# A linear-attention block on one core: per-tile norm of batch 0, float32r bias rows, and four moves in the order of work

## The chip, the cores and the metric

One core of a Trainium2 chip runs the whole program. The metric is the device time of one execution in microseconds (us). Three runs of the kernel before gave 91.97, 92.13 and 92.44, a median of 92.13 us.

## What is computed

The reference is one conditioned linear-attention block on `x` (8 batches, 256 tokens, 256 features, float32, 16 heads of 16):

```python
xn = layer_norm(x, norm_g, norm_b)
q, k, v = xn @ Wq + bq, xn @ Wk + bk, xn @ Wv + bv      # split into heads
q = softmax(q, axis=-1)                                 # over a head's 16 features
k = softmax(k, axis=1)                                  # over the 256 tokens
ctx = einsum('bnhd,bnhl->bhdl', k, v)
y = einsum('bnhd,bhdl->bnhl', q, ctx).reshape(B, T, D)
scale, shift = split(silu(emb) @ emb_W + emb_b, 2)      # emb and gate are cond
h = layer_norm(y, sn_g, sn_b) * (1.0 + scale) + shift
return x + gate * (silu(h) @ out_W + out_b)
```

## The kernel before

The program is written out by hand for each engine: TensorE (PE), VectorE (DVE), ScalarE (ACT), GpSimd (POOL) and SyncE (SP) each have a block of their own with a fixed order of instructions, and semaphores tie them together. An engine that waits holds up everything behind the wait in its own block. The order of each block is the order of the calls at its end; nothing is planned by a program.

A batch is 256 tokens, held as T = 2 tiles of 128 tokens by 256 features; the features are C = 2 chunks of 128. `x_all` holds all batches and is overwritten by the output.

**Precision.** Products are made from float32r parts: a float32 value is split into a high part (`w_hi`, `xt_hi`, a float32r copy made by ACT) and a low part (`w_lo`, `xt_lo`, the difference, made by DVE). A projection is three products: high by high, high by low, low by high. Small products (bias rows, weight rows, embedding, context, attend) are plain float32; one such matmul is two instructions in the trace, a float32r matmul is one.

**Head of the program.** `keep_busy` (L223) runs float32 matmuls on a tile of ones. Since the norm's gain and offset are folded into the weights, each of Wq, Wk, Wv gets a row added to it: `row_bias` (L242) and `row_bias_k` (L246) start a PSUM group with bias / D, `row_weight` (L251) adds the offset's part from `coef` and the raw weight, and `weight_full` on DVE (L521) makes `w_f` = raw weight times gain plus that row. `bk_part` and `coef` are made by POOL (L1015, L1017), which has to wait for the small load `vec`. Batch 0's norm is: `stats_x(0)` on DVE (L502; `bn_stats`, `bn_aggr` and the eps add for both tiles), `power_x(0)` on POOL (L923, one power for both tiles), xhat on DVE (L661), `transpose_x(0)` on PE (L227), `hi_x(0)` on ACT and `split_x(0)` on DVE. For later batches ACT makes the moments (`moments_x`, L777) and POOL makes xhat (`normalise_x`, L934).

PE's order at the start is: `keep_busy(7)`, k's bias, k's row, transposes of batch 0, v's bias and row, k's high parts (`project_k0_hi`, L259), q's bias and row, k's low part (`project_k0_lo`, L273), the embedding product (L447), v of batch 0, transposes of batch 1, transposes of exp(k), q of batch 0, its context; then the loop over batches 1 to 6 (L456).

**Loads and stores.** SP issues x of batch 0, Wk, Wv, Wq, x of batch 1, the embedding weight, and after a wait x of batches 2 and 3, x of 4 to 7, the output weight and two broadcasts. ACT issues `vec` and `bqv_row` (the bias rows of q and v, one partition). At the end SP stores the batches 0 to 6 in order (L199 to L204): batches 0 to 4 wait for `res_done`, counted by POOL's `add_residual` (L980), batches 5 and 6 for `next_done`, counted by DVE's `finish_next` (L642). Batch 7 is stored in two tiles from ACT's queue (L918) after DVE's `finish_last` (L648). POOL adds the residuals of batches 2, 3 and 4 in one go at the end of its block (L1058).

Of the kernel before, what the change touches and what calls it, by code (L numbers as in the profile page):

```python
# [7 lines left out]
F32 = mybir.dt.float32  # L8

F32R = mybir.dt.float32r  # L10
# [9 lines left out]
def linear_attention_block(nc, x, cond, wq, wk, wv, emb_w, out_w, out_b, vectors, bqv, out):  # L20
# [16 lines left out]
    with ctx:  # L37
# [30 lines left out]
        inv_row = sb("inv_row", [1, P])  # L68
# [4 lines left out]
        bk_part = sb("bk_part", [P, C])  # L73
# [68 lines left out]
        coef_done, bk_done = sem("coef_done"), sem("bk_done")  # L142
# [39 lines left out]
        def _(sp):  # L182
# [5 lines left out]
            weight("v", wv)  # L188
            weight("q", wq)
            sp.dma_start(x_all[:, 1, :, :], x_dram[:, 1, :, :]).then_inc(x_in[1], 16)  # L190
# [8 lines left out]
            for b in range(L):  # L199
                if b < L - 2:  # L200
                    sp.wait_ge(res_done, b + 1)
                else:
                    sp.wait_ge(next_done, b - (L - 2) + 1)
                sp.dma_start(out_dram[:, b, :, :], x_all[:, b, :, :]).then_inc(stored, 16)  # L204
# [15 lines left out]
        def _(pe):  # L220
# [21 lines left out]
            def row_bias(k, dst):  # L242

                mm(dst, inv_row[:, :], bqv_row[:, k, :], start=True, stop=False)

            def row_bias_k():  # L246
                for c in range(C):
                    mm(ps_t[:, 0, c * P:(c + 1) * P], bk_part[:, c:c + 1].to_broadcast([P, P]),
                       ident[:, :], start=(c == 0), stop=False)

            def row_weight(n, dst):  # L251

                pe.wait_ge(w_in[n], 16)
                for c in range(C):
                    ins = mm(dst, coef[:, c:c + 1].to_broadcast([P, P]), w_raw[n][:, c, :],
                             start=False, stop=(c == C - 1))
                ins.then_inc(u_mm[n], 1)
# [170 lines left out]
            keep_busy(7)  # L428
            pe.wait_ge(bk_done, 1)
            pe.wait_ge(ident_done, 2)  # L430
            row_bias_k()
            pe.wait_ge(coef_done, 2)
            row_weight("k", ps_t[:, 0, :])
            transpose_x(0)
            pe.wait_ge(row_in, 16)
            pe.wait_ge(inv_done, 1)
            row_bias(1, ps_y[:, 0, 0:D])
            row_weight("v", ps_y[:, 0, 0:D])
            project_k0_hi()
            row_bias(0, ps_y[:, 1, 0:D])  # L440
            row_weight("q", ps_y[:, 1, 0:D])
            project_k0_lo()
# [58 lines left out]
        def _(dve):  # L501
            def stats_x(b):  # L502
# [6 lines left out]
                if b < 1:  # L509
                    dve.wait_ge(mv1_done, 2 * (b + 1))  # L510
                    dve.tensor_scalar(ve1[:, b, :], mv1[:, b, :, 1], EPS, None, ALU.add).then_inc(ve0_done, 1)
# [136 lines left out]
            def finish_last(t):  # L648
                dve.wait_ge(o_mm, L + t + 1)
                if t == 0:  # L650
# [3 lines left out]
            stats_x(0)  # L654
            dve.wait_ge(vec_in, 16)
            dve.wait_ge(tanh_c_done, 1)
            dve.scalar_tensor_tensor(out=silu_c2[:, :, :], in0=tanh_c[:, :, :], scalar=1.0, in1=cond_v,
                                     op0=ALU.add, op1=ALU.mult).then_inc(silu_c_done, 1)
            dve.wait_ge(rstd1_done, 1)
            for t in range(T):  # L660
                dve.tensor_scalar(xhat[:, t, :], x_all[:, 0, t, :], mv1[:, 0, t, 0:1], rstd1[:, 0, t:t + 1],  # L661
                                  ALU.subtract, ALU.mult).then_inc(xhat0_done, 1)
            weight_full("k", ps_t[:, 0, :])
            split_x(0)
            for c in range(C):
                dve.wait_ge(w_hi_done["k"], c + 1)
                dve.tensor_tensor(w_lo["k"][:, c, :], w_f["k"][:, c, :], w_hi["k"][:, c, :].bitcast(F32),
                                  ALU.subtract).then_inc(w_lo_done["k"], 1)
            weight_full("v", ps_y[:, 0, 0:D])
            stats_x(1)  # L670
            weight_full("q", ps_y[:, 1, 0:D])
            weight_lo("v")
            k_max(0)
# [71 lines left out]
        def _(act):  # L745
# [106 lines left out]
            nc.scalar.preload_act_table(ACT.Exp)  # L852
            act.wait_ge(vec_in, 16)
            nc.scalar.activation(tanh_c[:, :, :], cond_v, ACT.Tanh, scale=0.5).then_inc(tanh_c_done, 1)
            for c in range(C):
                act.wait_ge(w_f_done["k"], c + 1)
                nc.scalar.activation(w_hi["k"][:, c, :], w_f["k"][:, c, :], ACT.Identity).then_inc(w_hi_done["k"], 1)
                if c == 0:
                    hi_x(0)
# [223 lines left out]
```

## Time and profile before

| | us |
|---|---|
| median of three runs | 92.13 |
| the profiled execution's own time | 91.86 |
| its span, first to last instruction | 90.1 |
| PE busy | 85.0 |
| DVE busy | 69.5 |
| POOL busy | 64.5 |
| ACT busy | 56.4 |

The trace covers the span; the execution's own time is 1.76 us longer. Times in the rows are in us from the start of the span. Busy times of PE are modelled for matmuls that overlap, so the chain of work that ended last, in order of time, is the better guide to what a group of matmuls costs: it counts each group from the end of the one ahead of it to its own end.

### The profile page before, as it was taken

The page shows a single profiled execution, that of the slowest core. Times are in us where ns is not written, and L with a number is a line of the kernel's source. Part 1 is how long each engine was busy: PE and PEld are TensorE (multiplying, and loading weights), DVE is VectorE, ACT ScalarE, POOL GpSimd, SP SyncE. Part 2 cuts the span into 40 slices and gives each one's busy share as a digit, 9 for nine tenths or more (in the row PEclk, how much of TensorE's full clock was granted, in tenths as well). Part 3 has the DMA queues.
Part 4 walks back from the last instruction along what each step waited for, and adds up shares of the span by engine and source line. Part 5 has one row for each costly group of instructions (what it writes and reads, how often), then busy time and mean ns, then how long its engine had stood idle before and what let it go on. Part 6 is the DMA issues. An engine that isn't in the chain of part 4 may idle for free.

```text
span 90.1 us, 2073 instructions
## 1 busy us (share of the span) xinstructions
PE 85.0 (94%) x690; PEld 82.5 (91%) x690; DVE 69.5 (77%) x176; ACT 56.4 (63%) x156; POOL 64.5 (72%) x107
## 2 busy tenths in 40 slices
PE   5979999999999999999999999999999999999950
PEld 5957799999999999999999999999999988999940
DVE  0467889679997599899979969496959728999860
ACT  1405337928636979979897694938492679619500
POOL 6450084396999999899989989399939965687900
PEclk9999999999999999999999999999999999999998
DMA  2999997000000000000000000003000300000576
GB/s 42 317 354 358 362 422 305 0 7 0 0 4 0 11 0 4 0 0 0 0 7 0 0 0 0 0 0 116 7 0 0 116 4 4 7 0 0 198 287 213
DMA packets 4188, 7.09 MB, mean 79 GB/s; under 512 B 465, under 2 KB 1873, under 8 KB 4050
## 3 DMA queue, kind: packets, MB, share of 16 engines
q1 hardware_dynamic: 3744, 6.69, 20.6%
q10 hardware_dynamic: 434, 0.28, 1.0%
q8 instruction: 5, 0.08, 0.3%
q14 instruction: 5, 0.04, 0.1%
HBM read 4.87 MB, written 2.10 MB: 77 GB/s over the span
## 4 chain that ended last, share of the span: by engine, by line
PE 87%; DVE 5%; DMA 3%; POOL 1%; issue 1%; POOLq 0%
PE ps_y L382 9%; PE ps_y L369 7%; PE ps_v L299 6%; PE ps_v L303 6%; PE ps_v L301 6%; PE ps_q L303 5%; PE ps_q L299 5%; PE ps_q L301 5%; PE ps_x L351 4%; PE ps_x L238 4%; PE ps_t L339 4%; PE ps_k L289 4%; PE ps_k L292 4%; PE ps_k L290 4%; DMA x_all<-in_x 3%; PE ps_s L395 3%
## 5 line engine op out<-in xcount | busy, mean ns | idle before, releaser
L928 POOL TENSOR_TENSOR rstd<-ve,minus_half 128x2 f32<-128x2 f32 x8 | 5.6, 696 | 8.4 <-ACT nm L780 8.2
L976 POOL TENSOR_TENSOR x_all<-x_all,gob 128x512 f32<-128x512 f32 x8 | 10.3, 1282 | 0.6
L938 POOL TENSOR_SCALAR xhat<-x_all,rstd,nmr 128x256 f32<-128x256 f32 x14 | 8.4, 612 | 2.1 <-PE ps_x L238 1.9
L382 PE MATMUL ps_y<-ctx_bd,eq 128*128 128x136 f32 x64 | 8.8, 280 | 0.1
L505 DVE BATCH_NORM_STATS2 st<-x_all 128x6 f32<-128x256 f32 x16 | 5.9, 412 | 3.6 <-DMA x_all<-in_x 3.6
L517 DVE SCALAR_TENSOR_TENSOR xt_lo<-ps_x,xt_hi 128x512 fp32r<-128x512 f32 x8 | 5.5, 692 | 3.7 <-ACT xt_hi L750 3.7
L382 PEld LDWEIGHTS ps_y<-ctx_bd,eq 128*128 128x128 f32 x64 | 8.0, 190 | 0.3 <-issue 0.3
L965 POOL TENSOR_SCALAR yhat<-y,rstd,nmr 128x256 f32<-128x256 f32 x14 | 7.7, 556 | 0.7
L289 PE MATMUL ps_k<-xt_hi,wk_hi 128*128 128x256 f32 x28 | 7.9, 304 | 0.0
L544 DVE TENSOR_REDUCE qmax<-ps_q 128x32 f32<-128x512 f32 x8 | 5.4, 675 | 3.2 <-PE ps_q L303 3.2
L763 ACT ACTIVATE ek<-ps_k,nkmax 128x256 f32<-128x256 f32 x16 | 7.4, 478 | 0.6 <-DVE nkmax L534 0.6
L795 ACT ACTIVATE v_tok<-ps_v 128x512 f32<-128x512 f32 x8 | 4.8, 596 | 4.3 <-PE ps_v L303 4.3
L369 PE MATMUL ps_y<-v_tok,ek_tok 128*128 128x128 f32 x56 | 7.4, 275 | 0.0
L290 PE MATMUL ps_k<-xt_hi,wk_lo 128*128 128x256 f32 x28 | 7.3, 280 | 0.0
L954 POOL TENSOR_TENSOR rstd<-ve,minus_half 128x2 f32<-128x2 f32 x7 | 4.9, 705 | 3.0 <-ACT nm L788 2.9
L299 PE MATMUL ps_q<-wq_hi,xt_hi 128*128 128x256 f32 x32 | 7.0, 300 | 0.0
L299 PE MATMUL ps_v<-wv_hi,xt_hi 128*128 128x256 f32 x32 | 7.0, 298 | 0.0
L369 PEld LDWEIGHTS ps_y<-v_tok,ek_tok 128*128 128x128 f32 x56 | 6.8, 191 | 0.0
L983 POOL TENSOR_TENSOR x_all<-o_g,x_all 128x512 f32<-128x512 f32 x5 | 6.3, 1287 | 0.5 <-DVE o_g L604 0.5
L774 ACT ACTIVATE rec_mask<-head_mask,krec 128x8 f32<-128x8 f32 x16 | 4.0, 302 | 4.1 <-DVE krec L540 4.1
L303 PE MATMUL ps_v<-wv_lo,xt_hi 128*128 128x256 f32 x32 | 6.4, 281 | 0.0
L301 PE MATMUL ps_v<-wv_hi,xt_lo 128*128 128x256 f32 x32 | 6.4, 281 | 0.0
(181 smaller groups left out, 286.8 us busy)
## 6 DMA issues: line engine op xcount, KB each, us to landing
out<-x_all SPq DMA_DIRECT2D x7, 256.0 KB, 2.0
x_all<-in_x SPq DMA_DIRECT2D x1, 1024.0 KB, 8.0
gate_bc<-in_cond SPq DMA_DIRECT2D x1, 1024.0 KB, 9.8
x_all<-in_x SPq DMA_DIRECT2D x2, 256.0 KB, 3.3
emb_sb<-in_emb_W SPq DMA_DIRECT2D x1, 512.0 KB, 4.7
x_all<-in_x SPq DMA_DIRECT2D x1, 512.0 KB, 5.7
wk_raw<-in_Wk SPq DMA_DIRECT2D x1, 256.0 KB, 3.0
wv_raw<-in_Wv SPq DMA_DIRECT2D x1, 256.0 KB, 3.5
```

The costliest lines, as they stand in the source:

```text
L289: mm(ps_k[:, h, :], w_hi["k"][:, c, cols], xt_hi[:, par, c, :], start=(c == 0), stop=False)
L290: mm(ps_k[:, h, :], w_lo["k"][:, c, cols], xt_hi[:, par, c, :], start=False, stop=False)
L299: mm(dst, hi(c), w_hi[n][:, c, :], start=(c == 0), stop=False)
L301: mm(dst, lo(c), w_hi[n][:, c, :], start=False, stop=False)
L303: ins = mm(dst, hi(c), w_lo[n][:, c, :], start=False, stop=(c == C - 1))
L369: ins = mm(dst[:, h, :], ek_tok[:, t, cols], v_tok[:, t, cols], start=(t == 0), stop=(t == T - 1))
L382: ins = mm(ps_y[:, t, h * HC * W:(h + 1) * HC * W], eq[:, b % 2, h, t * P:(t + 1) * P], ctx_bd[:, h, :, :], start=True, stop=True)
L763: nc.scalar.activation(ek[:, h, :], ps_k[:, h, :], ACT.Exp, bias=nkmax[:, h:h + 1], accum_out=ksum[:, h:h + 1]).then_inc(ek_done, 1)
L938: ins = nc.gpsimd.tensor_scalar(xhat[:, t, :], x_all[:, b, t, :], rstd1[:, b, t:t + 1], nmr1[:, b, t:t + 1], ALU.mult, ALU.add)
L965: nc.gpsimd.tensor_scalar(yhat[:, t, :], y[:, b % 2, t, :], rstd2[:, b % 2, t:t + 1], nmr2[:, b % 2, t:t + 1], ALU.mult, ALU.add).then_inc ...
L976: nc.gpsimd.tensor_tensor(x_all[:, b, :, :], x_all[:, b, :, :], gob[:, :].unsqueeze(1).to_broadcast([P, T, D]), ALU.add).then_inc(xres_don ...
L983: nc.gpsimd.tensor_tensor(x_all[:, b, :, :], o_g[:, b % 4, :, :], x_all[:, b, :, :], ALU.add).then_inc(res_done, 1)
```

## The change

Batch 0's statistics, eps add, power and xhat go tile by tile (`stats_x0`, `power_x0`). The bias rows become float32r, split into a high part (made by ACT) and a low part (DVE for k, POOL for q and v); q's and v's bias rows follow their weight rows instead of leading them, and k's bias row moves behind the transposes of batch 0. `keep_busy` runs 8 products instead of 7. x of batch 1 is loaded ahead of Wq; its statistics stand on DVE right behind batch 0's xhat, and its moments on ACT ahead of the high part of Wv. On ACT the split of batch 0's xhat stands ahead of both high parts of Wk, and batch 0's exp(k) ahead of the high part of Wq. On DVE `silu_c2` moves behind k's low part, and the order around `k_max(0)` changes. On PE k's low part runs ahead of q's weight row. SP stores batch 5 ahead of batch 4.

```diff
@@ -65,12 +65,16 @@
-        inv_row = sb("inv_row", [1, P])
+        inv_row = sb("inv_row", [1, P], F32R)
+        bqv_hi = sb("bqv_hi", [1, 2, D], F32R)
+        bqv_lo = sb("bqv_lo", [1, 2, D], F32R)
-        bk_part = sb("bk_part", [P, C])
+        ident_r = sb("ident_r", [P, P], F32R)
+        bk_hi = sb("bk_hi", [P, C], F32R)
+        bk_lo = sb("bk_lo", [P, C], F32R)
...
@@ -186,8 +192,8 @@
             sp.dma_start(x_all[:, 0, :, :], x_dram[:, 0, :, :]).then_inc(x_in[0], 16)
             weight("k", wk)
             weight("v", wv)
+            sp.dma_start(x_all[:, 1, :, :], x_dram[:, 1, :, :]).then_inc(x_in[1], 16)
             weight("q", wq)
-            sp.dma_start(x_all[:, 1, :, :], x_dram[:, 1, :, :]).then_inc(x_in[1], 16)
             sp.dma_start(emb_sb[:, :, :], emb_w.rearrange("(c p) n -> p c n", p=P)).then_inc(emb_in, 16)
             sp.wait_ge(w_in["k"], 16)
             sp.dma_start(x_all[:, 2:4, :, :], x_dram[:, 2:4, :, :]).then_inc(x_in[2], 16)
@@ -196,7 +202,7 @@
             sp.dma_start(gate_bc[:, :, :].rearrange("p b d -> p (b d)"),
                          cond.rearrange("b d -> (b d)").partition_broadcast(P)).then_inc(gate_in, 16)
             sp.dma_start(outb_bc[:, :], out_b.partition_broadcast(P)).then_inc(gate_in, 16)
-            for b in range(L):
+            for b in (0, 1, 2, 3, L - 2, L - 3, L - 1):
                 if b < L - 2:
                     sp.wait_ge(res_done, b + 1)
                 else:
@@ -239,22 +245,29 @@
                                                   xhat[:, t, c * P:(c + 1) * P], ident[:, :])
                 ins.then_inc(xt_mm, 1)
-            def row_bias(k, dst):
-
-                mm(dst, inv_row[:, :], bqv_row[:, k, :], start=True, stop=False)
-
-            def row_bias_k():
-                for c in range(C):
-                    mm(ps_t[:, 0, c * P:(c + 1) * P], bk_part[:, c:c + 1].to_broadcast([P, P]),
-                       ident[:, :], start=(c == 0), stop=False)
-
             def row_weight(n, dst):
                 pe.wait_ge(w_in[n], 16)
                 for c in range(C):
-                    ins = mm(dst, coef[:, c:c + 1].to_broadcast([P, P]), w_raw[n][:, c, :],
+                    mm(dst, coef[:, c:c + 1].to_broadcast([P, P]), w_raw[n][:, c, :], start=(c == 0), stop=False)
+
+            def row_bias(n, k, dst):
+
+                pe.wait_ge(row_in, 16)
+                pe.wait_ge(inv_done, 1)
+                pe.wait_ge(bqv_lo_done, 1)
+                mm(dst, inv_row[:, :], bqv_hi[:, k, :], start=False, stop=False)
+                mm(dst, inv_row[:, :], bqv_lo[:, k, :], start=False, stop=True).then_inc(u_mm[n], 1)
+
+            def row_bias_k(dst):
+                pe.wait_ge(ident_r_done, 1)
+                pe.wait_ge(bk_lo_done, 1)
+                for c in range(C):
+                    cols = slice(c * P, (c + 1) * P)
+                    mm(dst[:, cols], bk_hi[:, c:c + 1].to_broadcast([P, P]), ident_r[:, :], start=False, stop=False)
+                    ins = mm(dst[:, cols], bk_lo[:, c:c + 1].to_broadcast([P, P]), ident_r[:, :],
                              start=False, stop=(c == C - 1))
-                ins.then_inc(u_mm[n], 1)
+                ins.then_inc(u_mm["k"], 1)
             def project_k0_hi():
@@ -425,21 +438,18 @@
                             lambda c: s_lo[:, L, c, toks], L).then_inc(o_mm, 1)
             pe.wait_ge(ones_done, 1)
-            keep_busy(7)
-            pe.wait_ge(bk_done, 1)
-            pe.wait_ge(ident_done, 2)
-            row_bias_k()
+            keep_busy(8)
             pe.wait_ge(coef_done, 2)
             row_weight("k", ps_t[:, 0, :])
+            pe.wait_ge(ident_done, 2)
             transpose_x(0)
-            pe.wait_ge(row_in, 16)
-            pe.wait_ge(inv_done, 1)
-            row_bias(1, ps_y[:, 0, 0:D])
+            row_bias_k(ps_t[:, 0, :])
             row_weight("v", ps_y[:, 0, 0:D])
+            row_bias("v", 1, ps_y[:, 0, 0:D])
             project_k0_hi()
-            row_bias(0, ps_y[:, 1, 0:D])
+            project_k0_lo()
             row_weight("q", ps_y[:, 1, 0:D])
-            project_k0_lo()
+            row_bias("q", 0, ps_y[:, 1, 0:D])
             pe.wait_ge(silu_c_done, 1)
             pe.wait_ge(emb_in, 16)
             for j in range(2 * C):
@@ -506,9 +516,15 @@
                 dve.wait_ge(st1_done, 2 * (b + 1))
                 for t in range(T):
                     dve.bn_aggr(mv1[:, b, t, :], st1[:, b, t, :]).then_inc(mv1_done, 1)
-                if b < 1:
-                    dve.wait_ge(mv1_done, 2 * (b + 1))
-                    dve.tensor_scalar(ve1[:, b, :], mv1[:, b, :, 1], EPS, None, ALU.add).then_inc(ve0_done, 1)
+
+            def stats_x0(t):
+
+                dve.wait_ge(x_in[0], 16)
+                dve.bn_stats(st1[:, 0, t, :], x_all[:, 0, t, :]).then_inc(st1_done, 1)
+                dve.wait_ge(st1_done, t + 1)
+                dve.bn_aggr(mv1[:, 0, t, :], st1[:, 0, t, :]).then_inc(mv1_done, 1)
+                dve.wait_ge(mv1_done, t + 1)
+                dve.tensor_scalar(ve1[:, 0, t:t + 1], mv1[:, 0, t, 1:2], EPS, None, ALU.add).then_inc(ve0_done, 1)
             def split_x(b):
                 dve.wait_ge(xt_hi_done, b + 1)
@@ -651,26 +667,29 @@
                     dve.wait_ge(xres_done, B)
                 dve.tensor_tensor(x_all[:, L, t, :], out_last[t], x_all[:, L, t, :], ALU.add).then_inc(last_done, 1)
-            stats_x(0)
-            dve.wait_ge(vec_in, 16)
-            dve.wait_ge(tanh_c_done, 1)
-            dve.scalar_tensor_tensor(out=silu_c2[:, :, :], in0=tanh_c[:, :, :], scalar=1.0, in1=cond_v,
-                                     op0=ALU.add, op1=ALU.mult).then_inc(silu_c_done, 1)
-            dve.wait_ge(rstd1_done, 1)
             for t in range(T):
+                stats_x0(t)
+            dve.wait_ge(bk_hi_done, 1)
+            dve.scalar_tensor_tensor(out=bk_lo[:, :], in0=bk_v, scalar=1.0 / D, in1=bk_hi[:, :].bitcast(F32),
+                                     op0=ALU.mult, op1=ALU.subtract).then_inc(bk_lo_done, 1)
+            for t in range(T):
+                dve.wait_ge(rstd1_done, t + 1)
                 dve.tensor_scalar(xhat[:, t, :], x_all[:, 0, t, :], mv1[:, 0, t, 0:1], rstd1[:, 0, t:t + 1],
                                   ALU.subtract, ALU.mult).then_inc(xhat0_done, 1)
+            stats_x(1)
             weight_full("k", ps_t[:, 0, :])
             split_x(0)
             for c in range(C):
                 dve.wait_ge(w_hi_done["k"], c + 1)
                 dve.tensor_tensor(w_lo["k"][:, c, :], w_f["k"][:, c, :], w_hi["k"][:, c, :].bitcast(F32),
                                   ALU.subtract).then_inc(w_lo_done["k"], 1)
+            dve.wait_ge(tanh_c_done, 1)
+            dve.scalar_tensor_tensor(out=silu_c2[:, :, :], in0=tanh_c[:, :, :], scalar=1.0, in1=cond_v,
+                                     op0=ALU.add, op1=ALU.mult).then_inc(silu_c_done, 1)
             weight_full("v", ps_y[:, 0, 0:D])
-            stats_x(1)
+            k_max(0)
+            weight_lo("v")
             weight_full("q", ps_y[:, 1, 0:D])
-            weight_lo("v")
-            k_max(0)
             weight_lo("q")
             stats_x(2)
             stats_x(3)
@@ -850,18 +869,22 @@
             act.dma_start(bqv_row[:, :, :], bqv).then_inc(row_in, 16)
             nc.scalar.preload_act_table(ACT.Exp)
+            act.wait_ge(ident_done, 2)
+            nc.scalar.activation(ident_r[:, :], ident[:, :], ACT.Identity).then_inc(ident_r_done, 1)
             act.wait_ge(vec_in, 16)
+            nc.scalar.activation(bk_hi[:, :], bk_v, ACT.Identity, scale=1.0 / D).then_inc(bk_hi_done, 1)
             nc.scalar.activation(tanh_c[:, :, :], cond_v, ACT.Tanh, scale=0.5).then_inc(tanh_c_done, 1)
+            act.wait_ge(row_in, 16)
+            nc.scalar.activation(bqv_hi[:, :, :], bqv_row[:, :, :], ACT.Identity).then_inc(bqv_hi_done, 1)
+            hi_x(0)
             for c in range(C):
                 act.wait_ge(w_f_done["k"], c + 1)
                 nc.scalar.activation(w_hi["k"][:, c, :], w_f["k"][:, c, :], ACT.Identity).then_inc(w_hi_done["k"], 1)
-                if c == 0:
-                    hi_x(0)
-            weight_hi("v")
             act.wait_ge(eps_done, 1)
             moments_x(1)
+            weight_hi("v")
+            exp_k(0)
             weight_hi("q")
-            exp_k(0)
             copy_v(0)
             hi_x(1)
             copy_ek(0)
@@ -920,16 +943,17 @@
         @block.gpsimd
         def _(pool):
+            def power_x0(t):
+                pool.wait_ge(ve0_done, t + 1)
+                nc.gpsimd.tensor_tensor(rstd1[:, 0, t:t + 1], ve1[:, 0, t:t + 1], minus_half[:, t:t + 1],
+                                        ALU.pow).then_inc(rstd1_done, 1)
+
             def power_x(b):
-                if b == 0:
-                    pool.wait_ge(ve0_done, 1)
-                else:
-                    pool.wait_ge(ve1_done, 2 * b)
+                pool.wait_ge(ve1_done, 2 * b)
                 nc.gpsimd.tensor_tensor(rstd1[:, b, :], ve1[:, b, :], minus_half[:, :], ALU.pow).then_inc(rstd1_done, 1)
-                if b >= 1:
-                    pool.wait_ge(rstd1_done, b + 1)
-                    nc.gpsimd.tensor_tensor(nmr1[:, b, :], nm1[:, b, :], rstd1[:, b, :],
-                                            ALU.mult).then_inc(nmr1_done, 1)
+                pool.wait_ge(rstd1_done, T + b)
+                nc.gpsimd.tensor_tensor(nmr1[:, b, :], nm1[:, b, :], rstd1[:, b, :],
+                                        ALU.mult).then_inc(nmr1_done, 1)
             def normalise_x(b):
                 pool.wait_ge(nmr1_done, b)
@@ -1012,14 +1036,18 @@
                                         channel_multiplier=sign).then_inc(mask_done, 1)
                 pool.wait_ge(mask_done, n + 2)
             pool.wait_ge(vec_in, 16)
-            nc.gpsimd.tensor_scalar(bk_part[:, :], bk_v, 1.0 / D, None, ALU.mult).then_inc(bk_done, 1)
             for c in range(C):
                 nc.gpsimd.tensor_scalar(coef[:, c:c + 1], b_v[:, c:c + 1], g_v[:, c:c + 1], 1.0 / D, ALU.subtract,
                                         ALU.mult).then_inc(coef_done, 1)
             pool.wait_ge(half_done, 1)
-            power_x(0)
+            for t in range(T):
+                power_x0(t)
             for h in range(C):
                 nc.gpsimd.tensor_copy(ctx_bd[:, h, :, DH:W], head_mask[:, :, DH:W]).then_inc(den_done, 1)
+            pool.wait_ge(xhat0_done, T)
+            pool.wait_ge(bqv_hi_done, 1)
+            nc.gpsimd.tensor_tensor(bqv_lo[:, :, :], bqv_row[:, :, :], bqv_hi[:, :, :].bitcast(F32),
+                                    ALU.subtract).then_inc(bqv_lo_done, 1)
             power_x(1)
             normalise_x(1)
             power_x(2)
```

## Rows read from the trace of the kernel before

**Rows 1.** The page: busy us and shares; the chain's shares by engine.

```profile
PE 85.0 (94%) x690; PEld 82.5 (91%) x690; DVE 69.5 (77%) x176; ACT 56.4 (63%) x156; POOL 64.5 (72%) x107
...
PE 87%; DVE 5%; DMA 3%; POOL 1%; issue 1%; POOLq 0%
```

**Rows 2.** The chain in order of time: start us, us, what.

```profile
3.56 0.76 DVE st L505 x2
...
4.94 0.74 POOL rstd L928
5.71 0.75 DVE xhat L661 x2
6.50 0.65 PE ps_x L238 x4
7.15 0.62 PE ps_y L244 x2
7.78 1.06 PE ps_y L255 x4
8.84 0.47 PE ps_k L265 x4
...
11.95 1.68 PE ps_s L447 x16
...
17.45 0.89 PE ps_y L369 x8
...
27.19 0.44 PE ps_x L351 x4
...
86.92 0.42 DVE x_all L652
```

**Rows 3.** Stretches: length, PE, PEld, DVE, ACT, POOL busy us, clock, DMA share, GB/s.

```profile
85.90:86.40 0.50, 0.50 (x7) 0.50 (x6) 0.48 (x2) 0.00 (x0) 0.00 (x0) 1.00 0.08 29
86.40:89.20 2.80, 0.48 (x5) 0.28 (x3) 0.66 (x2) 0.00 (x0) 0.00 (x0) 1.00 1.02 365
```

**Rows 4.** Timeline: start us, us, engine, line, operation, count [idle before].

```profile
1.05 3.24 PE L225 MATMUL ps_k<-ones 128*128 128x128 f32 x14 [1.05 <-POOL ones L999]
...
3.90 0.23 POOL L1015 TENSOR_SCALAR bk_part<-vec 128x2 f32<-128x2 f32 x1 [1.12 <-DMA vec<-in_vectors]
4.11 0.58 POOL L1017 TENSOR_SCALAR coef<-vec 128x1 f32<-128x1 f32 x2
...
4.34 0.25 DVE L508 BATCH_NORM_AGGREGATE mv<-st 128x2 f32<-128x6 f32 x2
4.62 0.17 DVE L511 TENSOR_SCALAR ve<-mv 128x2 f32<-128x2 f32 x1
...
20.17 1.29 POOL L1029 TENSOR_TENSOR wo_lo<-wo_raw,wo_hi 128x512 fp32r<-128x512 f32 x1
...
79.92 0.55 POOL L1056 TENSOR_TENSOR rstd_l<-ve_l,minus_half 128x1 f32<-128x1 f32 x1
```

**Rows 5.** The page's DMA issues: count, KB each, us from issue to landing.

```profile
x_all<-in_x SPq DMA_DIRECT2D x2, 256.0 KB, 3.3
```

**Rows 6.** Head and first loop pass, columns as in rows 3.

```profile
6.44:17.48 11.04, 10.98 (x78) 9.80 (x79) 9.01 (x26) 6.18 (x19) 3.15 (x5) 1.00 0.82 307
19.61:26.78 7.17, 7.17 (x64) 7.17 (x63) 7.00 (x21) 4.26 (x14) 6.16 (x10) 1.00 0.00 1
```

**Rows 7.** Timeline: Wq's high part (ACT), batch 1's shifted q (DVE).

```profile
12.41 0.63 ACT L755 ACTIVATE wq_hi<-wq_f 128x512 fp32r<-128x512 f32 x1 [1.02 <-DVE wq_f L524]
...
26.09 0.69 DVE L551 TENSOR_TENSOR q_sh<-ps_q,qmax 128x512 f32<-128x512 f32 x1
```

**Rows 8.** Timeline of the end: POOL, DVE and ACT's DMA queue.

```profile
81.75 3.77 POOL L983 TENSOR_TENSOR x_all<-o_g,x_all 128x512 f32<-128x512 f32 x3 [0.50 <-DVE o_g L604]
...
84.16 0.68 DVE L645 TENSOR_TENSOR x_all<-ps_t,x_all 128x512 f32<-128x512 f32 x1
...
86.67 1.06 ACTq L918 DMA_DIRECT2D out<-x_all  x2
```

More of the change, by code:

```diff
@@ L141, in linear_attention_block @@
         ident_done, mask_done, den_done = sem("ident_done"), sem("mask_done"), sem("den_done")
-        coef_done, bk_done = sem("coef_done"), sem("bk_done")
+        coef_done, ident_r_done = sem("coef_done"), sem("ident_r_done")
+        bk_hi_done, bk_lo_done = sem("bk_hi_done"), sem("bk_lo_done")
+        bqv_hi_done, bqv_lo_done = sem("bqv_hi_done"), sem("bqv_lo_done")
         u_mm = {n: sem(f"u{n}_mm") for n in "qkv"}
@@ L1002, in _ @@
             nc.gpsimd.memset(ident[:, :], 0.0).then_inc(ident_done, 1)
-            nc.gpsimd.memset(inv_row[:, :], 1.0 / D).then_inc(inv_done, 1)
+            nc.gpsimd.memset(inv_row[:, :].bitcast(F32), 1.0 / D).then_inc(inv_done, 1)
             pool.wait_ge(ident_done, 1)
```

## The prediction

> **What bounds the kernel now.** The page comes first. TensorE (PE) is busy in 94% of the span and carries 87% of the chain that ended last; DVE, DMA and POOL have the rest [rows 1]. So a gain must take work off PE's queue, start that queue sooner, or shorten what follows its last matmul. The chain in order of time says where each can be had [rows 2]. Up to 6.50 us the chain is not PE: DVE takes statistics of both token tiles of batch 0, POOL raises them to the power -1/2, DVE writes xhat, and only then do the four transposes start. From 6.50 PE runs without a gap to the embedding product, which ends at 13.63, and into the batches. Third, the stretch after the last matmul: the last DVE add ends at 87.34 [rows 2] but the span at 90.1, and the 16 DMA engines are at 0.08 in 85.90 to 86.40 and then full until 89.20 [rows 3]. The end is a queue of stores, and shortly before it the engines stood idle.
>
> The profiled execution took 91.86 us for a span of 90.1; the median of the runs is 92.13, so 0.27 is added to a result reckoned from the trace. About 0.5% (0.46 us) is what a measurement can tell from no change.
>
> **1. Batch 0's norm by tiles.** Now: statistics 0.75, aggregation 0.25, eps 0.17, power 0.74, xhat 0.75 with gaps, from 3.56 to 6.50 [rows 2, 4]. After: one tile's chain is 0.41 (just over half the pair) + 0.16 + 0.17 with two gaps of 0.03, so tile 0's variance is there at 4.36. POOL is in its coef pair until 4.69 now; with bk_part's 0.23 gone that ends at 4.46 [rows 4]. A power of 128x1 takes 0.55 near the end [rows 4]; I take 0.57: tile 0 from 4.50 to 5.07. DVE has tile 1's variance at about 5.10, POOL starts 0.15 later as it does now, ends at 5.82, and xhat of tile 1 runs 5.86 to 6.27 (0.41 for one). Transposes start at 6.31: **0.19 sooner**. If the 128x1 power cost as much as 128x2, 0.02; at best 0.25. bk_lo (about 0.17) lies on DVE while it waits for the powers, at no cost.
>
> **2. Bias rows.** Each float32 row for q and v is two instructions of one partition by 256 columns, 0.62 on the chain, both behind 6.50 [rows 2]. Float32r at 256 columns took 0.47 for four, 0.12 each, so hi and lo make 0.24 a row. Two rows: 1.24 becomes 0.48, **0.76 less**. No row shows float32r with one partition; the bounds are 0.12 and 0.31 each (the float32 instruction's price, no gain), and I take 0.12, the same type and width.
>
> k's bias stood ahead of the transposes, where PE waited for xhat anyway. Now its four float32r matmuls of 128 columns stand behind them, on the path. No row shows float32r at 128 columns. From below, 0.105 each: the embedding's 16 instructions have 8 columns only and still take 1.68, each with its own weights. From above, float32's 128-column product: eight instructions for four matmuls took 0.89 [rows 2]. I take 0.11 each, **0.44 more**, nearest to the other instructions of one pass. The Trainium skill, "TensorE: Matmul & The Clock Gate", section on the back-to-back issue gap, gives 56 ns for an isolated 128-column matmul, by which the four would cost 0.22 and the sum would be 0.22 better; the embedding rows speak for the weight load as the floor.
>
> keep_busy gains two instructions of 0.23 (3.24 for 14, [rows 4]): PE is done with it at 4.75, k's weight row (four like v's 1.06) ends at 5.9, still 0.4 ahead of the transposes. Cost nothing.
>
> **3. Order on PE.** k's low part moves ahead of q's row: the same instructions in another order, no time by itself. Its cover: w_lo of k must be there. By my times PE runs transposes 6.31 to 6.96, k's bias to 7.40, v's row to 8.46, v's bias to 8.70, k's high parts to 9.65, low to 10.13, q's row and bias to 11.43, embedding to 13.11. DVE: statistics of batch 1 to 7.23, wk_f 7.44 to 8.31, xt_lo to 8.93, w_lo of k at 9.28 and 9.62, against 9.65 and 9.89 when PE wants them. ACT splits xt at 7.0 and w_hi of k at 8.37 and 8.79, against 8.70 and 8.95. Nothing waits, but by 0.2 to 0.4 only. bqv_lo on POOL (about 1.29, as a 128x512 operation there, [rows 4]) follows xhat: 6.35 to 7.65, wanted at 8.46. It needs the bias row landed; that DMA is issued just behind vec's, which is there at 3.90 [rows 4]; landing past 6.4 would cost PE a wait of the same length.
>
> **4. x and statistics of batch 1.** x of batch 1 takes q's place on SP; a 256 KB load of x took 3.3 [rows 5], and q's slot comes 0.5 earlier. It is wanted at 6.2; landed at 5.5 to 6.1, no wait. wq is wanted only at 10.1. On POOL the norm of batch 1 starts some 2 us sooner behind bqv_lo and is wanted at 14.6: no gain, no loss.
>
> **5. The DVE queue.** In 6.44 to 17.48 DVE is busy 9.01 of 11.04 [rows 6]. After, it starts this work at 6.20 and also has silu_c2 (0.17). New waits: 0.2 for k's bias, 0.1 for w_hi of v, and 0.7 ahead of q's low part, since ACT makes w_hi of q (0.63, [rows 7]) only after DVE's wq_f, with batch 0's exponentials ahead of it. 6.20 + 9.18 + 1.0 = 16.4, when q of batch 0 is out of PE at 16.9: 0.5 in hand. That margin matters: in the first loop pass DVE is busy 7.00 of 7.17 (19.61 to 26.78), and the shifted q is done at 26.78, 0.41 before the transposes that read it begin to count on the chain [rows 2, 6, 7].
>
> **6. Stores.** Before, POOL adds residuals of batches 2, 3, 4 in a row from 81.75, done at 83.0, 84.3 and 85.52; DVE finishes batch 5 at 84.84, but its store stands behind batch 4's on SP [rows 8]. From issue to first bytes is about 0.8 (85.55 to 86.40). From 86.40 the three stores of 256 KB and the last two of 128 KB take 2.80 at full engines [rows 3]. Swapped, batch 5 goes at 84.88 and its bytes follow batch 3's, which end near 85.9; the engines stay full, the same bytes end near 88.65 in place of 89.2: **0.56 less**. Bounds: 0 if the last 128 KB store (the second of two issues in 86.67 to 87.73, [rows 8]) takes as long anyway; 0.73 if it meets empty engines.
>
> **Sum.** -0.19 - 0.76 + 0.44 - 0.56 = -1.07: 91.86 becomes 90.79 in a profile, 91.06 beside the median; 91.05.
>
> **Rivals.**
> - *k's bias at float32's price* (0.89 for four): 0.45 given back, 91.5. For it: no row of this type at this width. Chance 0.20.
> - *The end doesn't move:* the last store's own latency decides, 91.6. Against: engines full up to 89.2. 0.10.
> - *DVE becomes the pace:* its margin of 0.5 is used up by the new waits; PE's gain of 0.5 goes into waits on q_sh in the first pass, 91.6. 0.13.
> - *The bias rows are no cheaper* in float32r with one partition: 0.76 back, 91.8. It is the case in which the change doesn't do what it says. 0.05.
> - *PE's clock falls, slower than before.* Place: PE's gap ahead of the transposes, with the k bias no longer in front. The granted clock is 1.00 in 6.44 to 17.48 (2.4 GHz, [rows 6]), yet keep_busy's 128-column instructions take 0.23 at the start and the context's, of the same shape, 0.11 [rows 2, 4]: PE has run at half pace at the start. A stretch at half pace costs half its length; it decides against the change from 3.1 us (1.07 + 0.46, doubled) on, about as long as keep_busy needed. Four us give 93.0. Against: the gap is 0.4 to 0.6 long, as now. The Trainium skill, the same page, part 1 on the clock gate, says that the slower level is the default and activity releases it; by that a gap too long or work too thin ahead of it would give this case. No row here shows the clock lost in a gap. Chance 0.07, other losses included.
>
> The forecast has 0.45. Faster by over 0.5% (under 91.67): most of the forecast (0.43), of the k bias case (0.17), a little over half of the two at 91.6 (0.15): 0.75. Within 0.5%: 0.18. Slower: 0.07. The range runs from 90.7 (best bounds of start and end, and 0.1 of scatter) to 91.8, which takes in all cases but the last and part of those near it.
>
> **What would show it.** After: transposes of batch 0 near 6.3 in the chain; the q and v bias 0.24 each; the k bias 0.44 (or 0.9) behind the transposes; embedding ending near 13.1; no PE wait on q_sh near 26; at the end, engines full without a gap from 85.7 on, and traffic that ends 1.3 after the last DVE add in place of 1.9. It is wrong if PE waits for w_lo of k or for wk_f, if the k bias takes 0.9, or if the span still ends 2.7 after the last add.

## The result, and the profile after

The kernel before had a median of 91.97 us in the 22 runs beside the changed one. The changed kernel's median is 93.16 (91.16 to 94.33, 22 runs). In 13 of its runs the mean granted clock of TensorE was 0.981 or 0.982, and those took 92.86 to 94.33. The comparison leaves these out, and one more at the full clock (92.58, over 1.5% above the fastest, 91.16); by the other eight the ratio is 0.995 (0.9925 to 0.9974), half a per cent faster. The forecast was 91.05, a gain of 1.1%, so it was wrong twice: the clock case, given 0.07, came in more than half of the runs, and without it the gain was about half of what was forecast.

The profiled execution of the changed kernel took 93.14 us for a span of 91.4, with the clock at 0.981. Its chain in order of time, start us, us, what, stands against [rows 2]:

```profile
0.80 3.06 DMA vec<-in_vectors
...
4.67 0.57 POOL rstd L948
...
6.35 0.14 issue
6.49 0.63 PE ps_x L244 x4
7.11 0.06 PE ps_t L267
7.17 0.11 PE ps_t L268
7.28 0.12 PE ps_t L267
7.40 0.11 PE ps_t L268
7.51 0.92 PE ps_y L252 x4
8.42 0.31 PE ps_y L259
8.74 0.12 PE ps_y L260
8.85 0.79 PE ps_k L278 x4
...
10.59 0.86 PE ps_y L252 x4
11.45 0.31 PE ps_y L259
11.76 0.12 PE ps_y L260
11.88 1.88 PE ps_s L457 x16
13.76 0.34 PE ps_v L312 x2
...
19.20 0.89 PE ps_y L382 x8
```

Read it from the top. The transposes start at 6.49; before they started at 6.50. k's bias is there as four pieces of 0.40 together, behind the transposes. A bias row is 0.31 + 0.12, not 0.24, and what stands behind it is dearer: the embedding product takes 1.88 where it took 1.68. PE reaches v of batch 0 at 13.76, 0.13 later than before (13.63). From there to the end of batch 0's context it took 4.71 before (13.63 to 18.34) and takes 6.33 now (13.76 to 20.09): 1.62 more for the same matmuls. The stretches of the same execution (length, busy us of PE, PEld, DVE, ACT, POOL, then granted clock, DMA share, GB/s) show why:

```profile
14.60:15.00 0.40, 0.40 (x4) 0.40 (x4) 0.40 (x2) 0.00 (x0) 0.00 (x0) 0.50 0.92 376
...
17.80:18.00 0.20, 0.20 (x4) 0.20 (x3) 0.20 (x1) 0.20 (x1) 0.00 (x0) 1.00 0.00 0
```

The granted clock, 1.00 (2.4 GHz) until then, goes to 0.50 (1.2 GHz) at about 14.3 and is back at 17.7. PE had no idle time there: it is busy for the whole of every stretch. What it had done up to 0.5 us before the fall is q's one-partition bias row and the embedding's 8-column products, 2.31 us of the chain from 11.45 to 13.76; between these and the fall stand only the first products of v.

At the end (chain, then stretches as above) the last add ends at 89.22 and the traffic near 90.5, 1.3 later; before it was 1.9 [rows 2, 3]:

```profile
88.80 0.42 DVE x_all L668
```

```profile
87.20:87.60 0.40, 0.40 (x5) 0.40 (x5) 0.24 (x1) 0.00 (x0) 0.16 (x1) 1.00 1.05 410
...
90.40:90.80 0.40, 0.00 (x0) 0.00 (x0) 0.00 (x0) 0.00 (x0) 0.00 (x0) 1.00 0.25 82
```

So the stores did what was forecast, the head of the program gave nothing, and the fall of the clock took more than the stores gave.

### The profile page after: what moved, and what is told of

Read it like the earlier page. It is cut to its first block, busy times and chain, and to the rows that moved or that the text cites. A ratio compares the mean times of both kernels' runs of the same rounds, so it can differ in the third digit from the quotient of the medians.

```text
span 91.4 us, 2085 instructions
## 1 busy us (share of the span) xinstructions
PE 86.6 (95%) x692; PEld 84.2 (92%) x692; DVE 69.8 (76%) x178; ACT 57.6 (63%) x159; POOL 65.3 (71%) x108
## 4 chain that ended last, share of the span: by engine, by line
PE 88%; DMA 3%; DVE 3%; POOL 2%; issue 1%; POOLq 0%
PE ps_y L395 8%; PE ps_y L382 7%; PE ps_v L316 6%; PE ps_v L312 6%; PE ps_v L314 6%; PE ps_q L312 5%; PE ps_q L316 5%; PE ps_q L314 5%; PE ps_x L244 4%; PE ps_t L352 4%; PE ps_x L364 4%; PE ps_k L305 4%; PE ps_k L302 4%; PE ps_k L303 4%; DMA vec<-in_vectors 3%; PE ps_s L408 3%
## 5 line engine op out<-in xcount | busy, mean ns | idle before, releaser
L953 POOL TENSOR_TENSOR rstd<-ve,minus_half 128x2 f32<-128x2 f32 x7 | 4.9, 697 | 8.8 <-ACT nm L799 8.8
L962 POOL TENSOR_SCALAR xhat<-x_all,rstd,nmr 128x256 f32<-128x256 f32 x14 | 7.7, 560 | 2.0 <-PE ps_x L244 1.8
L769 ACT ACTIVATE xt_hi<-ps_x 128x512 fp32r<-128x512 f32 x8 | 4.8, 598 | 3.8 <-PE ps_x L244 3.6
L978 POOL TENSOR_TENSOR rstd<-ve,minus_half 128x2 f32<-128x2 f32 x7 | 4.9, 703 | 2.9 <-ACT nm L807 2.8
```

Source lines behind the costliest of these rows:

```text
L962: ins = nc.gpsimd.tensor_scalar(xhat[:, t, :], x_all[:, b, t, :], rstd1[:, b, t:t + 1], nmr1[:, b, t:t + 1], ALU.mult, ALU.add)
```

## The experiments

### The stores alone

The kernel before, with one line changed:

```diff
-            for b in range(L):
+            for b in (0, 1, 2, 3, L - 2, L - 3, L - 1):
```

> Only the order of stores is changed in the kernel before (batch 5 ahead of 4). Theory A (the end is a queue of stores behind an idle stretch): 0.5 to 0.6 us less, about 91.4, traffic ending 1.3 us after the last DVE add in place of 1.9. Rival (the last store's own latency decides): within 0.1 us of the kernel before. The granted clock stays near 0.996 in every run, since PE's work is the same.

Measured: 91.44 (6 runs) against 92.04, ratio 0.9938 (0.9919 to 0.9957), clock 0.998 or more. That is 0.57 us of 92.04. Its stretches at the end:

```profile
85.60:86.40 0.80, 0.80 (x9) 0.80 (x8) 0.78 (x2) 0.00 (x0) 0.00 (x0) 1.00 1.06 394
86.40:88.50 2.10, 0.43 (x4) 0.23 (x2) 0.61 (x2) 0.00 (x0) 0.00 (x0) 1.00 1.02 363
88.50:89.50 1.00, 0.00 (x0) 0.00 (x0) 0.00 (x0) 0.00 (x0) 0.00 (x0) 0.86 0.15 48
```

The idle stretch of 85.90 to 86.40 [rows 3] is filled, and the queue ends some 0.6 sooner. Theory A holds. This one line gave about as much as the whole change gave in runs at the full clock: the ratios are 0.9938 and 0.995, and their intervals overlap. So no gain of the other parts together is to be seen.

### What takes the clock down

Three variants of the changed kernel ran on the same chip. First, k's low part behind q's bias again, with the orders on DVE and ACT that go with it:

```diff
-            project_k0_lo()
             row_weight("q", ps_y[:, 1, 0:D])
             row_bias("q", 0, ps_y[:, 1, 0:D])
+            project_k0_lo()
```

> The changed kernel with k's low part behind q's row and bias again, and the order of k_max, w_lo of v and exp(k) on DVE and ACT as before. Theory T1 (PE's clock falls because q's bias rows and the embedding product, both little work for the array, stand in one stretch of 2.3 us): no run with a granted clock of 0.98, times of 91.0 to 91.6. Theory T2 (the float32r bias rows themselves are too little work, wherever they stand): about half of the runs still at 0.98 and above 92.8.

Measured: 3 of 7 runs at a clock of 0.981 (93.14 to 93.86), the others 91.31 to 91.75, ratio 0.9933 (0.9913 to 0.9953). T1 as I had put it, one unbroken stretch, fails: k's low part between the two did not keep the clock up. Its chain:

```profile
2.21 4.82 DMA x_all<-in_x
...
7.05 0.76 DVE st L515 x2
...
11.18 0.31 PE ps_y L259
11.49 0.12 PE ps_y L260
11.61 0.66 PE ps_k L290 x4
12.28 1.69 PE ps_s L457 x16
```

Now it is k's low part, right behind the bias row, that takes 0.66 in place of 0.47, and the embedding is back at 1.69. The extra 0.19 follows the bias row about. The chain also begins with the load of x of batch 1, which lands at 7.03.

Second, the embedding product behind v of batch 0:

```diff
+            project_v(0)
             pe.wait_ge(silu_c_done, 1)
             ...
-            project_v(0)
```

> The changed kernel with the embedding product behind v of batch 0, so that dense float32r products stand between q's bias and the embedding product. Theory T1: no run at 0.98, 91.0 to 91.6. Theory T2: still about half of the runs at 0.98 and above 92.8. If the embedding product alone takes the clock down, the fall comes later, near 16 to 17 us.

Measured: none of 12 runs below a clock of 0.998; but 91.92 us, ratio 0.9998 (0.9977 to 1.0019), against the 91.0 to 91.6 of theory T1. The clock stays, although PE stands idle ahead of the transposes for 0.67 us here as for 0.68 in the changed kernel's profile: that gap, where the prediction had looked, does not bring the fall. PE now waits for the low part of Wv, which the embedding product had covered; the chain runs through DVE until then:

```profile
11.70 0.73 DVE wv_lo L545
...
12.56 0.48 PE ps_v L312 x2
```

Third, the bias rows of q and v as one float32 product each, still behind their weight rows:

```diff
-                mm(dst, inv_row[:, :], bqv_hi[:, k, :], start=False, stop=False)
-                mm(dst, inv_row[:, :], bqv_lo[:, k, :], start=False, stop=True).then_inc(u_mm[n], 1)
+                mm(dst, inv_row[:, :].bitcast(F32), bqv_row[:, k, :], start=False, stop=True).then_inc(u_mm[n], 1)
```

> The changed kernel with q's and v's bias rows as one float32 product each on PE again, still behind their weight rows; all other engines as in the changed kernel. Theory T1: the thin stretch is longer still (2.5 us), the clock falls in as many runs or more. Theory T2: no run at 0.98. Without a fall the two rows should cost 0.2 to 0.4 us more on PE than in float32r (0.62 against 0.43 each in the trace).

Measured: 3 of 8 runs at 0.981, the others 91.60 to 92.00, ratio 0.9969 (0.9954 to 0.9985). T2 falls: the type of the bias rows is not the cause. The row costs 0.62 as expected, and the embedding behind it again 1.88:

```profile
11.42 0.62 PE ps_y L259 x2
12.04 1.88 PE ps_s L456 x16
```

A fourth run put the question to the kernel before: half of the embedding product done twice, nothing else.

```diff
-            for j in range(2 * C):
+            for j in (0, 1, 0, 1, 2, 3):
```

> The kernel before with the first half of the embedding product done twice: 8 more instructions of 8 columns, 0.84 us, and nothing else changed. Theory T1 (what takes PE's clock down is the length of the stretch of thin work, 1.7 us in the kernel before, 2.1 to 2.5 in those that fell): runs at a granted clock of 0.98 appear, 1.5 to 2.5 us above the others. Rival (the fall belongs to something else that the change does at the start): every run near 1.0, and 0.8 us above the kernel before (92.8).

Measured: 2 of 6 runs at a clock of 0.982 (94.36 and 95.13), the others 92.95 to 93.98, ratio 1.0142 (1.0102 to 1.0181). The ratio is 1.3 us, where 0.8 was expected. In the chain the product grows from 1.68 to 2.58, 0.90 more; in this profile PE also starts the transposes later, at 6.80 in place of 6.50. The product's line:

```profile
12.03 2.58 PE ps_s L447 x24
```

In the 58 runs of the kernel before beside my experiments the clock was never under 0.994. So more small products, and nothing else from the change, are enough to bring the fall; it doesn't need the change's start, nor float32r, nor k's low part ahead of q's row. What the variants that fell have in common is more small work close to the embedding product than the kernel before has: q's one-partition row right ahead of it or only k's low part (0.66) away, or eight further 8-column products. The kernel before has the same row 1.54 us ahead of the embedding (10.41 to 11.95 in its chain) and never fell. How much small work, and how close, is not shown: full products stood on both sides of the embedding in two of the variants that fell too.

### The statistics of batch 1

The changed kernel with batch 1's statistics behind wv_f again (and its moments behind the high part of Wv):

```diff
-            stats_x(1)
             weight_full("k", ps_t[:, 0, :])
...
             weight_full("v", ps_y[:, 0, 0:D])
+            stats_x(1)
```

> The changed kernel with the statistics of batch 1 on DVE behind wv_f again, and its moments on ACT behind the high part of Wv. Theory B (x of batch 1 lands near 7.0 us, and DVE waits for it ahead of wk_f, so PE waits ahead of k's high parts): PE reaches v of batch 0 0.3 to 0.6 us sooner than the changed kernel (13.76 there), undisturbed times 0.3 to 0.6 us below it, near 91.0. Rival (PE's own queue decides): within 0.1 us. The thin stretch is the same, so runs at 0.98 stay.

Measured: 4 of 12 runs at 0.981, the others 91.38 to 91.63, ratio 0.9947 (0.9931 to 0.9963): no gain over the changed kernel's 0.995. The wait is not removed but moved. wk_f starts at 7.49, only 0.30 sooner than in the changed kernel, because DVE now waits for k's bias row on PE, which the change put behind the transposes; PE's v of batch 0 starts 0.18 sooner (13.44 against 13.62 in the timelines), not 0.3 to 0.6. And POOL's norm of batch 1 ends so late that PE waits for it in front of batch 1's transposes. The timeline's line of wk_f, then the chain:

```profile
7.49 0.87 DVE L540 SCALAR_TENSOR_TENSOR wk_f<-wk_raw,vec,ps_t 128x256 f32<-128x256 f32 x2 [1.21 <-PE ps_t L268]
...
13.56 1.60 POOL xhat L962 x2
15.20 0.66 PE ps_x L244 x4
```

With the embedding product late as well:

```diff
+            project_v(0)
             pe.wait_ge(silu_c_done, 1)
...
-            project_v(0)
             transpose_x(1)
```

> As e6_stats_back, and the embedding product behind v of batch 0. T1 and B together: no run at 0.98, and no PE wait ahead of v of batch 0, so 0.5 to 0.9 us below the run with the embedding product late alone (91.92 median there): 91.0 to 91.4. If DVE's chain to the low part of Wv is long even without the statistics ahead, PE still waits there and the time stays near 91.9.

Measured: none of 11 runs below 0.998, but 92.26, ratio 1.0039 (1.0027 to 1.0051), 0.4% above the kernel before, and above both cases of the expectation. DVE reaches wv_lo only after the statistics, and PE waits for it from the end of q's bias to 12.59. So with the embedding late, the early place of the statistics is the better of the two (0.9998 against 1.0039); with the embedding in its place there is no difference (0.995 against 0.9947). And moving the embedding keeps the clock, but costs what the rest of the change gains at the full clock.

### Bias rows over 128 partitions

The same products, with zeros in the other 127 rows of the bias, so that PE has no bias product of one partition. ACT and POOL write the bias into row 0.

```diff
-        inv_row = sb("inv_row", [1, P], F32R)
-        bqv_hi = sb("bqv_hi", [1, 2, D], F32R)
-        bqv_lo = sb("bqv_lo", [1, 2, D], F32R)
+        inv_row = sb("inv_row", [P, P], F32R)
+        bqv_hi = sb("bqv_hi", [P, 2, D], F32R)
+        bqv_lo = sb("bqv_lo", [P, 2, D], F32R)
...
+            dve.memset(bqv_hi[:, :, :].bitcast(F32), 0.0).then_inc(zero_done, 1)
+            dve.memset(bqv_lo[:, :, :].bitcast(F32), 0.0).then_inc(zero_done, 1)
```

> The changed kernel with the bias rows of q and v as products over 128 partitions (the other 127 rows are zeros, written by DVE while it waits for x). Theory C (a switch between products of one partition and of 128 costs PE about 0.19 us each way, which is why a bias row costs 0.31 + 0.12 and the product behind it 0.2 more): each row 0.24 on the chain, the embedding product 1.69 in place of 1.88, PE reaches v of batch 0 0.3 to 0.7 sooner unless DVE holds it. Rival (the 0.31 is the wait for the bias parts): no change on the chain. The thin stretch falls to about 1.7 to 1.9 us, so fewer runs at 0.98 by T1.

Measured: 91.04 (90.88 to 91.28, 6 runs) against 91.92, ratio 0.9903 (0.9883 to 0.9922), no run under a clock of 0.999. The chain:

```profile
8.51 0.12 PE ps_y L260
8.63 0.12 PE ps_y L261
8.74 0.78 PE ps_k L279 x4
...
11.33 0.12 PE ps_y L260
11.45 0.12 PE ps_y L261
11.57 1.68 PE ps_s L458 x16
13.25 0.34 PE ps_v L313 x2
```

0.24 a row and 1.68 for the embedding: theory C holds, and v of batch 0 starts at 13.25 in place of 13.76. The rival, a wait for the bias parts, falls: they come from the same engines in the same order. The four kernels below stand on this one, and none of their 30 runs was under 0.997 either. What keeps the clock, the 128 partitions or the 0.39 us less from q's row to the end of the embedding (1.92 against 2.31), these runs do not separate. k's high parts still take 0.78: they wait for w_hi of k, and so for wk_f. In this profile wk_f waits neither for the load of x nor for batch 1's statistics but for k's bias row on PE:

```profile
7.64 0.87 DVE L541 SCALAR_TENSOR_TENSOR wk_f<-wk_raw,vec,ps_t 128x256 f32<-128x256 f32 x2 [0.27 <-PE ps_t L269]
```

### k's bias, the norm and the load

k's bias ahead of the transposes again:

```diff
-            transpose_x(0)
             row_bias_k(ps_t[:, 0, :])
+            transpose_x(0)
```

> The run with 128-partition bias rows (91.04), with k's bias ahead of the transposes of batch 0 again, where PE waits for xhat. Theory D (its 0.4 us stands on PE's path behind the transposes): the four matmuls vanish from the chain; PE reaches v of batch 0 up to 0.4 us sooner (13.25 there), 90.6 to 90.8. Rival E (x of batch 1 and DVE's statistics hold wk_f and so k's high parts): PE waits there instead, 90.9 to 91.1. No run at a clock of 0.98.

Measured: 90.77 (90.52 to 91.38, 6 runs) against 92.02, ratio 0.9866 (0.9836 to 0.9897), the lowest median of all. v of batch 0 starts at 12.79:

```profile
4.83 1.54 PE ps_t L253 x4
6.37 0.06 PE ps_t L268
...
6.65 0.11 PE ps_t L269
6.77 0.46 PE ps_x L245 x4
7.23 0.86 PE ps_y L253 x4
...
12.79 0.34 PE ps_v L313 x2
```

The ratio falls by 0.37% against the run above, 0.34 us, and v starts 0.46 earlier; the intervals of the two ratios overlap at their edges (0.9883 to 0.9897), so the size of the gain is not sure. It is not all theory D's. In this profile the four pieces have not vanished: they stand in the chain from 6.37 to 6.77, because k's row ended only at 6.37 and PE, not xhat (6.09), was late; the transposes start 0.20 later than in the run above. What is gained lies behind them: no bias row there, and transposes of 0.46 in place of 0.63. With wk_f ahead of the statistics as well:

```diff
-            stats_x(1)
             weight_full("k", ps_t[:, 0, :])
+            stats_x(1)
```

> As e11_bk_ahead, with wk_f ahead of batch 1's statistics on DVE. Theory E: 0.2 to 0.4 us below e11_bk_ahead, near 90.5, as nothing waits for x of batch 1 any more. Theory D alone: as e11_bk_ahead within 0.1, or slower since the low part of xt comes 1.0 us later on DVE.

Measured: 90.96 (90.26 to 91.47, 6 runs), ratio 0.9876 (0.9836 to 0.9917), no different: theory E's 0.2 to 0.4 does not come. Here the profile shows theory D's overlap: k's row ended at 5.88 and k's bias at 6.27, while xhat was still being made, and the transposes started at 6.47, 0.04 behind xhat. Batch 0's norm over both tiles at once, up to and with the power, in the version with 128-partition bias rows:

```diff
-                stats_x0(t)
+                dve.bn_stats(st1[:, 0, t, :], x_all[:, 0, t, :]).then_inc(st1_done, 1)
...
-            for t in range(T):
-                power_x0(t)
+            nc.gpsimd.tensor_tensor(rstd1[:, 0, :], ve1[:, 0, :], minus_half[:, :], ALU.pow).then_inc(rstd1_done, 2)
```

> The run with 128-partition bias rows, with batch 0's norm over both tiles at once again. By the prediction's first step: transposes 0.2 us later, 91.2. Rival (the load of the small vectors sets the start, through coef on POOL ahead of the first power): the transposes move by less than 0.1 and the time stays at 91.0.

Measured: 91.18 (91.07 to 91.64, 6 runs), ratio 0.9914 (0.9889 to 0.994) against 0.9903 with the norm by tiles. The intervals overlap, so a gain of 0.1 is neither shown nor excluded. In its profile the norm does not set the transposes: vec landed at 4.24, k's weight row took 2.07 (1.13 in the run above), and PE was busy with it until 7.12. The norm itself can still be compared: from the first statistic to the end of xhat it took 2.99 (4.04 to 7.03) whole, and 2.65 (3.77 to 6.42) by tiles in the run above.

```profile
0.80 3.44 DMA vec<-in_vectors
...
5.04 2.07 PE ps_t L253 x4
7.18 0.63 PE ps_x L245 x4
```

x of batch 1 behind Wq again, in the same version:

```diff
-            sp.dma_start(x_all[:, 1, :, :], x_dram[:, 1, :, :]).then_inc(x_in[1], 16)
             weight("q", wq)
+            sp.dma_start(x_all[:, 1, :, :], x_dram[:, 1, :, :]).then_inc(x_in[1], 16)
```

> The run with 128-partition bias rows, with x of batch 1 loaded behind Wq again. By the prediction's fourth step x lands 0.5 us later, here near 7.5, and DVE's statistics of batch 1, then wk_f and k's high parts move with it: 0.3 to 0.5 us slower, 91.3 to 91.5. Rival (loads of x land late wherever they stand in the queue): less than 0.1 slower.

Measured: 91.92 (91.16 to 92.56, 12 runs), ratio 0.9979 (0.9953 to 1.0005), 0.76% above the run it is made from, 0.7 us, more than the 0.3 to 0.5 expected. x landed at 7.90, where 7.5 was expected; in the run with 128-partition rows it had landed by 6.34. The load is the head of the chain:

```profile
2.73 5.17 DMA x_all<-in_x
...
7.92 0.76 DVE st L516 x2
...
9.91 0.81 PE ps_k L279 x4
```

Given the statistics' early place, the early load is needed; the rival is excluded.

## Why the prediction was wrong, point by point

Two steps failed. The step on the bias rows priced a one-partition row at 0.24 with nothing behind it; it took 0.43, and 0.20 more in the product behind it, so 0.52 was gained in place of 0.76. The step on the order had it that "Nothing waits, but by 0.2 to 0.4 only"; `w_hi` of k was late, since x of batch 1 landed late, and k's high parts took 0.32 more. And TensorE's clock, which the sum keeps at its upper level, fell in 13 of 22 runs and cost 1.62 in the profile.

**The stores were right.** 0.56 was forecast, 0.57 measured alone (0.40 to 0.75 by the interval), with the traffic 1.3 behind the last add.

**k's bias was right in its size:** 0.44 forecast, 0.40 on the chain. The Trainium skill, "TensorE: Matmul & The Clock Gate", section on the back-to-back issue gap, gave an estimate of 0.22, from its 56 ns for an isolated product; here the pieces took 0.06, 0.11, 0.12 and 0.11, as the rows of the embedding had said. That the weight load is the floor was argued and not tested. DVE's wait for it was counted too: wk_f was to start at 7.44, behind the end of k's bias at 7.40, and in the two runs above where x did not hold it, it started at 7.49 and 7.64.

**The bias rows of q and v were mis-sized.** The step took 0.12 for a one-partition float32r matmul "the same type and width". The two of a row took 0.31 and 0.12. The sign stood in [rows 2]: v's weight row took 1.06 behind a one-partition row, while the same four instructions take 0.86 to 0.92 behind full products. A weight row with its bias goes from 0.62 + 1.06 = 1.68 to 0.92 + 0.43 = 1.35 for v. For q it goes to 0.86 + 0.43 + 0.20 = 1.49, with the 0.20 in the embedding behind it. Behind v's row no such price shows, because k's high parts wait there anyway: they end 0.56 behind the second half of `w_hi` in this profile (9.08 to 9.64) and in the one with 128 partitions (8.96 to 9.52). With 128 partitions the rows cost the 0.24 forecast.

**The start gained in its own steps, and the profile hides it.** From the first statistic of batch 0 to the end of xhat the kernel before took 2.88 (3.56 to 6.44) and the changed one 2.65 (3.68 to 6.33), a little more than the 0.19 forecast. But x and vec landed 0.12 and 0.13 later in this execution, so coef ended at 4.57 where I had 4.46; and PE began 0.14 behind xhat, where I had 0.04. So the transposes moved by 0.01. In three variants with the same start, whose x landed 0.15 to 0.18 sooner than here, they stand at 6.30, 6.31 and 6.33, where the forecast had 6.31. With loads landing as in the kernel before, 0.13 is what is left (0.23 less 0.10).

**x of batch 1 landed late.** I had 5.5 to 6.1; it came at 6.84 in this profile and at 7.03 in the variant with k's low part late. The 3.3 that I took was the median of 2.7, the first load of the queue, and 3.9, the fifth; even 3.9 would have given 6.1, and here it took 4.6. So wk_f started at 7.79, where I had 7.44, and k's high parts took 0.79 in place of 0.47. A wait for wk_f was the prediction's own sign of being wrong. An early x alone would not have removed it: with 128 partitions, where x was in time, wk_f waited for k's bias, and k's high parts still took 0.78.

**The DVE queue was right** in that it did not become the pace: in the profiles of variants at full clock DVE still waited 0.5 for q of batch 0. The changed kernel's own profile is one with the low clock and can't show it.

The sum without the clock, with these sizes: -0.01 - 0.52 + 0.40 + 0.32 - 0.57 = -0.38, against 0.5% of 91.97, 0.46, with an interval of 0.24 to 0.69.

**The clock was a rival with the right price, but at the wrong place and with too small a chance.** I looked ahead of the transposes, for an idle gap above all; thin work is named there in one sentence only. PE was not idle: its clock fell behind small products, 7.8 us after the transposes had started, and the change put a one-partition row next to the embedding product, where the kernel before had k's low part. The price was right: half of the low stretch, 1.62 of about 3.4. The reason that made the chance small, a gap no longer than before, says nothing of the products that did it.

Left open: why only some executions lose the clock; no run tried it. And why the runs of the changed kernel at full clock still spread from 91.16 to 92.58. The landing of x and vec differs from profile to profile, and so does the pace of PE's first products: k's weight row took 1.13 in the changed kernel's profile, and 1.75 and 2.07 in two of the profiles above, where it held up the transposes. No run ties either to the times.

## What to carry to other kernels

Price an instruction together with what stands behind it: a matmul of another partition count cost more at its edges here, and the same four instructions at two prices in the trace of before were the sign. When you move an instruction, look for who waits for its result, not only for the time it takes on its own engine: with k's bias behind the transposes on PE, neither an early x nor late statistics brought wk_f on DVE much forward. A PE that was busy all the time still lost its clock behind a run of small products, so look at what stands together after a reorder, and time more than a few runs. And look at the store queue: an idle stretch just before a full one was the cheapest gain here, 0.57 us for one line.

## What the runs showed of the hardware

The granted clock fell to 0.50 with PE busy throughout (14.3 to 17.7 us) and came back while PE ran full products; with the same program it fell in 13 of 22 executions. A product of one partition next to products of 128 cost 0.19 us on the way in (0.31 in place of 0.12) and 0.19 to 0.20 on the way out, in k's low part (0.66 in place of 0.47) or the embedding (1.88 in place of 1.68), whichever came next; zeros in the other 127 rows removed both. A 256 KB load that took 2.6 to 3.2 us as the first of the queue took 3.9 to 5.2 as the fourth or fifth, over the profiles of all kernels here.
